# A causal mask added in four 64x64 tiles of the array instead of two full matmuls

### Which function is being tuned?

```python
scores = jnp.einsum('bhqd,bhkd->bhqk', q, k) * scaling
causal = jnp.tril(jnp.ones((T, T), dtype=bool))
scores = jnp.where(causal, scores, -jnp.inf)
attn = jax.nn.softmax(scores, axis=-1)
```

### What does the change do?

`masks` now writes each bank with a pair of 64x64 tiles: rows 64r to 64r+63 of the array serve bank r, and columns 64c to 64c+63 write partitions 64c to 64c+63 of it. The upper half of the queries (c = 0) gets the mask over 128 keys for both heads (256 columns moved), the lower half (c = 1) over its last 64 keys (128 columns moved). The mask constant becomes two stacked 64-row triangles, and the unused transposed mask, its load and its conversion go.

```diff
-        def masks(banks, mask, t):
-
-            for bank in banks:
-                diagonal = bank[:, :].rearrange("p (g k) -> p g k", g=2)[:, :, t * P:t * P + P]
-                both = mask[:, :].rearrange("p (a k) -> p a k", a=1).broadcast_to([P, 2, P])
-                mm = eng.matmul(diagonal, sh.ident_b[:, :], both, start=False, stop=True,
-                                skip_group_check=True)
-            return mm
+        def masks(banks, t):
+
+
+            for r in range(2):
+                p = 64 * r
+                for c in range(2):
+                    out = banks[r][64 * c:64 * c + 64, :].rearrange("p (g k) -> p g k", g=2)
+                    keys = P - 64 * c
+                    mm = eng.matmul(out[:, :, t * P + 64 * c:t * P + P], sh.ident_b[p:p + 64, p:p + 64],
+                                    sh.causal[p:p + 64, 0:keys].rearrange("p (a k) -> p a k", a=1)
+                                    .broadcast_to([64, 2, keys]), start=False, stop=True, skip_group_check=True)
+            return mm
...
-                last_S = masks(S[v % 2], sh.causal, v % 2)
+                last_S = masks(S[v % 2], v % 2)
...
-                eng.dma_start(cm[:, 0, :], args["c_causal"]).then_inc(const_loaded, 16)
-                eng.dma_start(cm[:, 1, :], args["c_causal_T"]).then_inc(const_loaded, 16)
+                eng.dma_start(causal_raw[:, :], args["c_causal"]).then_inc(const_loaded, 16)
...
-                eng.wait_ge(const_loaded, 48)
+                eng.wait_ge(const_loaded, 32)
                 eng.wait_ge(ident_loaded, 16)
                 eng.tensor_copy(sh.ident_b[:, :], sh.ident[:, :])
-                eng.tensor_copy(sh.causal[:, :], cm[:, 0, :])
-                eng.tensor_copy(sh.causal_T[:, :], cm[:, 1, :]).then_inc(sh.masks_set, 1)
+                eng.tensor_copy(sh.causal[:, :], causal_raw[:, :]).then_inc(sh.masks_set, 1)
...
-    causal = np.where(i[None, :] <= i[:, None], 0, NEG).astype(np.float32)
+    causal = np.where(i[None, :] <= i[:, None] % 64, 0, NEG).astype(np.float32)
```

More of the change, by code:

```diff
@@ L1880, in build @@
         sh.causal = sb("causal", [P, P], BF16)
-        sh.causal_T = sb("causal_T", [P, P], BF16)
         sh.ones = sb("ones", [P, P])
@@ L1884, in build @@
         sh.eps = sb("eps", [P, 1])
-        cm = sb("causal_raw", [P, 2, P])
+        causal_raw = sb("causal_raw", [P, P])
         sh.banks = [stack.enter_context(nc.psum_tensor(f"banks{i}", [P, 2 * 512], F32)) for i in range(4)]
@@ L2087, in host_constants @@
     ones_k = (i % 32 < 2).astype(np.float32)[:, None]
-    return {"c_ident": np.eye(P, dtype=np.float32), "c_ones_k": np.ascontiguousarray(ones_k), "c_causal": causal, "c_causal_T": np.ascontiguousarray(causal.T),
+    return {"c_ident": np.eye(P, dtype=np.float32), "c_ones_k": np.ascontiguousarray(ones_k), "c_causal": causal,
             "c_rot": np.ascontiguousarray(rot.astype(np.float32)), "c_mask": mask2.reshape(P, NT * 2 * P)}
```

### What did one profiled run look like?

One profiled execution on the slowest core, in us unless ns is written; L12 is line 12 of the kernel. 1 busy time (PEld: TensorE's weight loads), 2 busy tenths in 40 slices (PEclk: granted clock), 3 DMA queues, 4 the chain that ended last, 5 costly groups with the idle time before them and its releaser, 6 DMA issues.

```text
span 648.3 us, 18293 instructions
## 1 busy us (share of the span) xinstructions
PE 592.0 (91%) x6866; PEld 450.9 (70%) x6866; DVE 481.8 (74%) x966; ACT 479.7 (74%) x1033; POOL 327.4 (51%) x413
## 2 busy tenths in 40 slices
PE   2889999999999999874899999999999999999865
PEld 1556777776666666543678888887888888887754
DVE  2277777778988888844688887887878787877554
ACT  0357777777888888762588889799797997969552
POOL 4023444444222222116997698666766666766240
PEclk9989999999999999987799999999999999999998
DMA  2700000000000100002111111011111011111011
GB/s 77 219 1 3 3 1 3 3 1 3 2 2 1 51 2 2 2 1 65 37 27 37 46 31 31 5 28 31 30 31 23 11 30 31 30 31 31 6 38 32
DMA packets 22034, 16.81 MB, mean 26 GB/s; under 512 B 9098, under 2 KB 19132, under 8 KB 21948
## 3 DMA queue, kind: packets, MB, share of 16 engines
q1 hardware_dynamic: 21222, 15.31, 9.3%
q10 hardware_dynamic: 726, 0.33, 0.2%
HBM read 7.15 MB, written 1.05 MB: 13 GB/s over the span
## 4 chain that ended last, share of the span: by engine, by line
PE 81%; ACT 7%; issue 4%; DVE 4%; DMA 1%; POOL 0%; POOLq 0%; SPq 0%; DVEq 0%; ACTq 0%
PE banks L1269 11%; PE banks L442 8%; PE banks L386 6%; PE banks L356 6%; PE banks L1354 5%; PE banks L1341 5%; PE banks L1302 5%; PE banks L1391 5%; PE banks L1373 4%; PE banks L1328 4%; PE banks L397 3%; PE banks L1410 3%; PE banks L344 2%; PE banks L1318 2%; PE banks L464 2%
## 5 line engine op out<-in xcount | busy, mean ns | idle before, releaser
L650 DVE TENSOR_REDUCE attn_negmax<-banks 128x4 f32<-128x1024 f32 (+1 forms) x128 | 136.8, 1085 | 23.0 <-PE banks L397 18.3
L568 ACT ACTIVATE attn_probs<-banks 128x1024 f32<-128x1024 f32 (+1 forms) x128 | 117.5, 918 | 18.9 <-PE banks L386 15.2
L1269 PE MATMUL banks<-ffn_wqkvS,ffn_hT 128*128 128x512 f32 x288 | 83.1, 427 | 8.1 <-DVE ffn_by_sin L1692 4.9
L295 POOL TENSOR_SCALAR_AFFINE_SELECT attn_probs<-attn_probs 128x512 f32<-128x512 f32 x64 | 40.8, 638 | 92.5 <-ACT attn_probs L568 92.5
L284 POOL TENSOR_SCALAR x_all<-attn_y,attn_mv,attn_rstd 128x128 f32<-128x128 f32 x32 | 25.2, 798 | 103.3 <-ACT attn_rstd L586 90.5
L1529 ACT ACTIVATE ffn_probs<-banks,ffn_negmax 128x128 f32<-128x128 f32 x256 | 73.1, 376 | 2.2 <-DVE ffn_negmax L1710 2.0
L386 PE MATMUL banks<-attn_qm,attn_ks 32*128 32x256 f32 (+1 forms) x512 | 62.6, 321 | 5.3 <-ACT attn_probs L568 2.8
L1269 PEld LDWEIGHTS banks<-ffn_wqkvS,ffn_hT 128*128 128x128 f32 x288 | 53.6, 199 | 18.7 <-issue 4.8
L442 PE MATMUL banks<-attn_probs,va 128*32 128x256 f32 (+1 forms) x1024 | 62.5, 362 | 3.4 <-issue 2.9
L375 PE MATMUL banks<-attn_ks,attn_qs 32*128 32x256 f32 (+1 forms) x512 | 62.9, 323 | 0.3 <-ACT attn_qs L538 0.3
L386 PEld LDWEIGHTS banks<-attn_qm,attn_ks 32*128 32x128 f32 x512 | 38.7, 185 | 30.1 <-issue 13.8
(11 more groups left out here) (180 smaller groups left out, 1552.9 us busy)
## 6 DMA issues: line engine op xcount, KB each, us to landing
ffn_v_back<-ffn_v SPq DMA_DIRECT2D x16, 260.0 KB, 3.3
ffn_v_back<-ffn_v SPq DMA_DIRECT2D x16, 130.0 KB, 3.1
ffn_wqkv<-in_L_ffn_wqkv_dram SPq DMA_DIRECT2D x2, 768.0 KB, 5.3
out_dram<-x_all SPq DMA_DIRECT2D x4, 256.0 KB, 2.3
h<-h SPq DMA_DIRECT2D x16, 63.5 KB
ctx_all<-in_ctx_dram SPq DMA_DIRECT2D x1, 768.0 KB, 7.0
x_all<-in_x_dram SPq DMA_DIRECT2D x1, 512.0 KB, 4.6
ffn_wo<-in_L_ffn_wo_dram SPq DMA_DIRECT2D x2, 256.0 KB
```

The source lines that it names most:

```text
L568: eng.activation(probs[:, u, :, :, q0:T], sh.banks[1][:, :].rearrange("p (b a q) -> p b a q", b=2, a=2)[:, :, :, q0:T], ACT.Exp, scale=SM_ ...
L650: eng.tensor_reduce(negmax[:, m % 2, t, 8 * gp:8 * gp + 8] .rearrange("p (a c b) -> p c b a", c=2, b=2)[:, jp, :, :], sh.banks[2 * (u % 2) ...
L1269: mm = eng.matmul(out, hT[:, v % 2, f, t * P:t * P + P], weights.wqkvS[v // B][:, e, column:column + INNER], start=(i == 0), stop=(i == 2))
```

### How long did it take before?

| what | before |
|---|---|
| median of three runs (lowest to highest) | 651.74 us (651.58 to 654.46) |
| the profiled execution's own time | 650.03 us |
| its span | 648.3 us |
| PE busy, whole span | 592.0 us (91%) |
| PE weight loads busy | 450.9 us (70%) |
| VectorE / ScalarE / GpSimd busy | 481.8 / 479.7 / 327.4 us |
| mask matmuls, line 397 | 128, mean 282 ns from first column in to last result out |

### Did it help?

The edit cost 1.2% of the run time.

The changed kernel takes 660.92 us (median of 4 executions, 659.15 to 661.42) against 652.23 us (4 executions, 651.58 to 654.46): ratio 1.0122, 95% interval 1.0091 to 1.0154. It is 8.7 us slower, and its fastest execution is 4.7 us above the slowest one of the kernel before. The profiled execution took 659.15 us with a span of 657.4 us, 9.1 us over the span before.

A forecast was written before the change was run, and what follows sets the result against it. TensorE was taken to bound self-attention; +4.3 us (48 pairs) and -0.5 us (16 pairs) made +3.8 us at most, about half taken as +2 us, with at most 0.2 us saved at the start: 653.6 us, range 650 to 657.5.

The forecast's parts named there:

- What bounds self-attention: Self-attention: TensorE is busy for 121.94 of 125 us, so a mask pair's cost passes to the end almost whole.
- The steady price of a pair: All 64 mask pairs: 48 x (0.12 - 0.03) = +4.3 us, 16 x -0.03 = -0.5 us, together +3.8 us at most.
- a gain of 0.03 us for overlap: Each mask pair: four overlapping tiles, loads about 0.035 us apiece, end their columns at 0.18 us against 0.21 before.
- a new change of tile shape in 48 pairs: Mask pairs with whole-array work behind: the 64x64 shape differs from what follows, about 0.12 us each.
- halved this to +2 us: Sum over mask pairs: about half of +3.8 us, as waits absorb delay and tiles may overlap more closely.
- The row read for the sum: Self-attention's profile row: TensorE busy for 121.94 of 125 us at a granted clock of 0.99; matmuls priced at 2.4 GHz.
- the four tiles run one after another: Mask pairs: 768 columns take 0.32 us, plus the change of shape, 13 us in all, 664.5 us; no separate chance.
- they overlap perfectly: Mask pairs: the four tiles take 0.11 us, 48 x 0.02 - 16 x 0.10, about -1 us; no separate chance.

### Why was the prediction wrong?

**Main cause.** The forecast was 653.6 us and the kernel took 660.9. In the profiled executions, whose spans differ by 9.1 us, about 7.0 us are lost before 57 us, because TensorE ran at 1.2 GHz until about 54 us where the kernel before had reached 2.4 GHz for the rest of self-attention at 38.9 us, after a first stretch at that clock from 28.7 to 35.5 us: 256-column matmuls start 0.21 us apart where they had started 0.12 us apart. Tiles in the first 16 pairs alone gave 658.3 us, tiles in the last 48 alone 655.2 us, on a kernel before at 651.6.

**What bounds self-attention: right.** TensorE was said to be the bound, and a mask pair's cost to pass to the end. With tiles in the last 48 pairs alone the lag grew by 1.57 us over them and was still there at the last one.

**The steady price of a pair: right in sum by luck, wrong in its parts.** The prediction set a gain of 0.03 us for overlap against 0.12 us for a new change of tile shape in 48 pairs, +3.8 us at most. It halved this to +2 us, for delay taken up by waits and for closer overlap. Measured is 0.25 us for eight pairs, 2.0 us for 64. But the tiles overlap fully: four loads span 0.11 us, where 0.035 us had been set for each, so that about 0.10 us is gained by overlap and not 0.03. And the change of shape costs about what was read, 0.12 us, so the first whole-array matmul behind the mask starts 0.23 us after it as before. What is lost is the weight load that used to run under the second full matmul: it starts 0.23 us behind the mask's start where it had started 0.12 us behind it, and the work behind comes 0.06 us (transposes) to 0.10 us (the output projection: 98.80 to 99.57 before, 106.67 to 107.54 after) later. Where values follow, up to 0.09 us is gained. The Trainium skill, "TensorEngine Tiling (Array Packing)", section Key Properties, says that changing the tiling mode drains TensorE; the trace agrees, with the 0.12 us between the tiles' 0.11 us of loads and the next load at 0.23 us.

**The step that failed: the price of a pair was taken at the higher clock for all 64 pairs, and an effect of the change on the clock at nothing.** The row read for the sum, a granted clock of 0.99 from 25 to 150 us, was taken for the clock of every pair, and for one that the change leaves as it is. Neither holds. In the kernel before, the matmuls up to 28.7 us and from 35.5 to 38.9 us are 0.21 us apart, so the clock rises in the very stretch where the first masks are; and how soon it rises depends on them. In the traces of three kernels whose first 16 pairs have the full masks, the second low stretch lasted 3.4 us. With tiles in pairs 5 to 15 alone it lasted from 37.3 to about 54 us (granted clock 0.54 over 36 to 53 us), at 655.5 us on a kernel before at 652.3. With no mask at all in those pairs it lasted from 35.2 to 45.4 us, and in its trace the kernel was 1.3 us behind at pair 16 (kernels with the same masks as before lie at 0 to 1.2 us there), though about 3 us of TensorE's work was gone. (It took 654.1 us against 651.6; another 2.8 us of its trace's lag arise behind self-attention and were not traced to the masks.) The first stretch at the higher clock, from 28 to 33 us on, is in all six traces with full masks in the first five pairs and in none of the three with tiles alone there. Removing the unused constant's load and conversion alone gave 652.8 us on 651.6, nothing that can be measured.

The Trainium skill, "TensorE: Matmul & The Clock Gate", Part 1, says that the default state is throttled and activity releases the throttle. The traces agree in direction: without the full mask matmuls the low clock stays longer. They also show the lower clock while TensorE's matmuls leave hardly a gap: from 36 to 50 us the changed kernel's were busy for 13.78 of 14 us.

**The two other ends that were priced: not what happened.** One was that the four tiles run one after another (664.5 us). They overlap fully. The other was that they overlap perfectly and the kernel gains about 1 us; the overlap is that good, but the weight load that is no longer hidden was not in that sum.

**What stays open.** What it is in the full matmuls that brings the clock up sooner, and whether the tiles also hold it down. The kernel with both forms in its first 16 pairs did not tell: its low stretch lasted from 35.9 to 46.2 us, longer than with full matmuls alone, and its times fell in two groups (four executions near 654 us, six near 658). Four 512-column matmuls placed in TensorE's wait changed nothing in the time (660.6 us). The moment of the rise differs between executions and kernels (45 to 54 us in those with tiles or without masks), each trace is of one execution, and with the same masks up to pair 15 three traces lie up to 1.2 us apart there. Some 0.4 us of the 9.1 us of span arise behind self-attention and were not followed; in four of the experiments that part was near 3 us, so their medians may carry as much that is not the masks'.

### What carries over to other kernels?

Before pricing work near the start of a kernel, or behind a long wait of TensorE, look at the distance between equal matmuls there: if the clock is still rising, taking array work away can cost as much as it saves. From these rows one would keep a tiled form for stretches where the clock is up, and before work that is tiled too (here up to 0.09 us a pair was gained before the values); where whole-array work follows, its first weight load is no longer hidden. A kernel with tiles only before the values was not run. A wide stretch's mean clock says little about its first microseconds.

### What did the runs show of the hardware?

- The profile's granted clock reads 1.00 before its first reading: 1.00 over 36 to 50 us in the changed kernel, with 256-column matmuls 0.21 us apart, a distance that elsewhere goes with 0.51. The Trainium skill, "TensorE: Matmul & The Clock Gate", section Seeing it yourself, warns that such clock events have been seen to be unreliable; here it is the beginning that must be checked by spacing.
- TensorE can stay at the lower clock while it is busy throughout: 16.88 of 17 us, granted clock 0.54, with tiles in pairs 5 to 15.
- Dropping 22 mask matmuls gained nothing: the second low stretch of the clock lasted 10.2 us (35.2 to 45.4) where it had lasted 3.4 us, and the kernel took 654.1 us on 651.6 (ratio 1.0031, 1.0011 to 1.0052), part of it from behind self-attention.
- Four 64x64 weight loads span 0.11 us together, one 0.103 us.
